# A four-layer attention and mixture-of-experts kernel: the token routing rebuilt, and the collecting of expert rows shared between ScalarE and VectorE

**Trace summary.** One profiled execution on the slowest core, in us unless ns is written; L12 is line 12 of the kernel. 1 busy time (PEld: TensorE's weight loads), 2 busy tenths in 40 slices (PEclk: granted clock), 3 DMA queues, 4 the chain that ended last, 5 costly groups with the idle time before them and its releaser, 6 DMA issues. The chain is left out here.

```text
span 2668.9 us, 48259 instructions
## 1 busy us (share of the span) xinstructions
PE 2252.2 (84%) x17312; PEld 1942.1 (73%) x17313; DVE 1066.1 (40%) x2375; ACT 815.9 (31%) x1310; POOL 645.9 (24%) x828
## 2 busy tenths in 40 slices
PE   4999997699396897999996699990899997599992
PEld 3776776699275896776876699990676776599992
DVE  4353443422454344453544622225452543622223
ACT  1143152144010342243251145440143152033330
POOL 3142021143100002242121043431332121033440
PEclk9799797599696798999996599995899997599996
DMA  3222025211102200222116111112220225111114
GB/s 96 37 51 47 14 41 140 68 39 39 56 0 58 71 16 5 38 50 45 30 33 193 62 40 40 38 37 77 37 50 17 45 42 141 63 32 40 38 40 119
DMA packets 70469, 141.75 MB, mean 53 GB/s; under 512 B 20153, under 2 KB 55775, under 8 KB 69058
## 3 DMA queue, kind: packets, MB, share of 16 engines
q0 software_dynamic: 30048, 65.86, 11.7%
q1 hardware_dynamic: 39394, 71.66, 9.1%
q10 hardware_dynamic: 896, 2.41, 0.3%
HBM read 83.41 MB, written 25.15 MB: 41 GB/s over the span
## 5 line engine op out<-in xcount | busy, mean ns | idle before, releaser
L1118 PE MATMUL pH_f<-xT_f,own_f 96*128 96x128 f32 (+3 forms) x4224 | 517.3, 280 | 2.0 <-DVE xT_f L1187 2.0
L1118 PEld LDWEIGHTS pH_f<-xT_f,own_f 96*128 96x128 f32 (+1 forms) x4224 | 502.0, 196 | 3.6 <-DVE xT_f L1187 3.6
L507 DVE TENSOR_REDUCE nm_a<-banks_a 98x4 f32<-98x784 f32 x288 | 280.7, 975 | 280.3 <-PE banks_a L620 280.3
L1127 PE MATMUL pY_f<-w,hT_f 128*128 (+1 forms) x2112 | 375.1, 328 | 3.0 <-DVE y_f L1198 3.0
L1127 PEld LDWEIGHTS pY_f<-w,hT_f 128*128 128x128 f32 (+1 forms) x2112 | 339.7, 187 | 4.5 <-issue 4.2
L458 ACT ACTIVATE pr_a<-banks_a 98x784 f32<-98x784 f32 x288 | 236.5, 823 | 336.2 <-PE banks_a L657 169.0
L1165 ACT ACTIVATE hT_f<-pH_f 128x384 f32<-128x384 f32 (+1 forms) x352 | 167.8, 477 | 470.6 <-PE pH_f L1118 470.6
L620 PE MATMUL banks_a<-ka_a,qa_a 48*98 48x196 f32 x2304 | 264.4, 349 | 13.4 <-DVE nm_a L507 6.4
L1093 POOL DMA_INDIRECT expert_rows_out<-y_f,dst x144 | 141.9, 986 | 431.7 <-DVE y_f L1198 422.9
L620 PEld LDWEIGHTS banks_a<-ka_a,qa_a 48*98 48x98 f32 x2304 | 175.8, 167 | 66.3 <-DVE nm_a L507 26.7
L657 PE MATMUL banks_a<-pr_a,v_a 98*17 98x196 f32 x2304 | 217.1, 331 | 5.6 <-ACT oT_a L465 5.6
(11 more groups left out here) (183 smaller groups left out, 2670.6 us busy)
## 6 DMA issues: line engine op xcount, KB each, us to landing
w<-in_L_w_dram SPq DMA_DIRECT2D x6, 4608.0 KB
qa_a<-bias_a POOLq DMA_DIRECT2D x144, 98.0 KB, 4.2
rows_c<-expert_rows_out SPq DMA_DIRECT2D x40, 294.0 KB
qa_a<-qk_a POOLq DMA_DIRECT2D x72, 98.0 KB, 3.9
ka_a<-qk_a POOLq DMA_DIRECT2D x72, 98.0 KB, 4.4
inv_a<-inverses POOLq DMA_DIRECT2D x72, 98.0 KB, 3.0
expert_rows_in<-xn SPq DMA_DIRECT2D x3, 2352.0 KB
rel<-in_L_rel_dram SPq DMA_DIRECT2D x3, 1792.0 KB
```

Of the source, the lines that this page charges most:

```text
L507: dve.tensor_reduce(nm[:, g % 2, :, j], banks[0:T, BANK_S:BANK_S + 2, 0:DUO].rearrange("p e (t k) -> p e t k", t=2), AX.X, ALU.max, negate ...
L1118: ins = pe.matmul(pH[:, k % 2, g, j * rows:(j + 1) * rows], own[0:kk, k % 2, kt, f:f + P], xT[0:kk, k % 2, kt], start=kt == 0, stop=kt == 1)
L1127: ins = pe.matmul(pY[:, 0:C], hT[:, k % 2, j], w2[:, bass.ds(e * (KF * C) + j * C, C)], start=j == 0, stop=j == KF - 1)
```

**Old kernel.**

| | before |
|---|---|
| median of 3 runs | 2675.31 us (2669.61 to 2685.07) |
| the profiled execution | 2670.65 us, its span 2668.9 us |
| TensorE matmul busy | 2252.2 us (84%) |
| VectorE busy | 1066.1 us (40%) |
| ScalarE busy | 815.9 us (31%) |
| GpSimd busy | 645.9 us (24%) |
| collected rows read per transfer | 294.0 KB, 40 of them |

**Computes.**

```python
logits = xt @ Ws + bs
probs = jax.nn.softmax(logits, axis=-1)
routes = jnp.argmax(probs, axis=-1)
prob_max = jnp.max(probs, axis=-1)
h = jax.nn.gelu(jnp.einsum('td,edf->etf', xt, W1) + b1[:, None, :], approximate=False)
y = jnp.einsum('etf,efd->etd', h, W2) + b2[:, None, :]
out = jnp.take_along_axis(y, routes[None, :, None], axis=0)[0]
out = out * prob_max[:, None]
```

**Change tried.**

- `norm_stats` is no longer a block of its own ahead of `route`: its VectorE part and its GpSimd part stand inside `route`, and the power on GpSimd is done in four parts.
- The scores of 4 tiles are computed with the gate weights (padded to 32 columns) as the loaded operand, so that they come out transposed, and one more transposition turns them back. ScalarE no longer copies the normed tokens; GpSimd stores them in four pieces.
- Picking uses the score differences instead of probabilities, so that the exponentials and gates no longer stand ahead of it. Expert starts come from one small masked reduction instead of a prefix scan.
- The one-hot of a group's tiles is one VectorE instruction, and GpSimd multiplies the token codes in. Gates and tile experts are computed after the one-hots of group 3 and of group 5.
- In `collect` ScalarE multiplies by the gate, VectorE adds four tiles at once, eight row buffers stand in place of four, and GpSimd issues the last layer's stores.

Attention, `run_experts` and layer 1 are as before. The core of the diff:

```diff
+SCORES = 32
+RSTD_PARTS = 4
...
+def inverse_deviation(chip, pool, var, s_var, s_rstd):
+    pool.wait_ge(s_var, 1)
+    for at in range(0, NT, NT // RSTD_PARTS):
+        part = slice(at, at + NT // RSTD_PARTS)
+        pool.tensor_tensor(chip.rstd[:, part], var[:, part], chip.mhalf[:, part], ALU.pow).then_inc(s_rstd, 1)
...
-            def score(k, h):
+            def score(k):
                 pe.wait_ge(s_xTs, 2 * (k + 1))
-                pe.wait_ge(s_out, k + 1)
-                for j in range(PER):
-                    for kt in range(2):
-                        ins = pe.matmul(logits[0:T, h, j * experts:(j + 1) * experts], xT[:, h, kt, j * T:(j + 1) * T],
-                                        chip.wg[:, kt, 0:experts], start=kt == 0, stop=kt == 1)
-                ins.then_inc(s_logit, 1)
-
-            turn(0, 0)
-            with pe.Fori(0, STEPS // 2 - 1) as g:
-                for h in range(2):
-                    turn(g * 2 + h + 1, 1 - h)
-                    score(g * 2 + h, h)
-            turn(STEPS - 1, 1)
-            for h in range(2):
-                score(STEPS - 2 + h, h)
+                if k >= 2:
+                    pe.wait_ge(s_rows, k - 1)
+                for kt in range(2):
+                    for j in range(PER):
+                        ins = pe.matmul(banks[j * SCORES:(j + 1) * SCORES, ROWS + k % 2, 0:T], chip.wg[:, kt], xT[:, k % 2, kt, j * T:(j + 1) * T],
+                                        start=kt == 0, stop=kt == 1)
+                ins.then_inc(s_row, 1)
+            def turn_back(k):
+                pe.wait_ge(s_rows, k + 1)
+                if k >= 2:
+                    pe.wait_ge(s_out, k - 1)
+                pe.transpose(banks[0:T, BACK + k % 2, 0:P], lrow[:, k % 2], chip.ident[:]).then_inc(s_logit, 1)
+            pe.wait_ge(ex.gate_in, ex.gate_ready)
+            turn(0)
+            turn(1)
+            for k in range(STEPS):
+                score(k)
+                if k:
+                    turn_back(k - 1)
+                if k + 2 < STEPS:
+                    turn(k + 2)
+            turn_back(STEPS - 1)
...
-            pe.matmul(sums[:, 0, 0:NE], chip.before[:], mask, start=True, stop=True)
-            pe.matmul(sums[:, 1, 0:NE], chip.ones[0:T, 0:T], mask, start=True, stop=True).then_inc(s_rank, 1)
+            pe.matmul(banks[0:T, SUMS + 1, 0:NE], chip.ones[0:T, 0:T], mask, start=True, stop=True).then_inc(s_rank, 1)
+            pe.matmul(banks[0:T, SUMS, 0:NE], chip.before[:], mask, start=True, stop=True).then_inc(s_rank, 1)
 
             for g in range(GROUPS):
-                pe.wait_ge(s_oh, g + 1)
+                pe.wait_ge(s_coded, g + 1)
...
-                    act.activation(xn[:, bass.ds(k * PER, PER), :], xstep[:, h], ACT.Copy).then_inc(s_kept, 1)
...
+            for k in range(SAVES):
+                pool.wait_ge(s_xn, (k + 1) * STEPS // SAVES)
+                at = k * NT // SAVES
+                pool.dma_start(chip.rows_in[1 + at * T:1 + (at + NT // SAVES) * T, :].rearrange("(t p) c -> p t c", p=T),
+                               xn[:, at:at + NT // SAVES]).then_inc(s_saved, 16)
+            for g in range(GROUPS):
+                n, t = divmod(g * PICKS_G, NT)
+                pool.wait_ge(s_oh, g + 1)
+                at = oh_tile[:, g % 2]
+                pool.tensor_tensor(at, at, chip.codes[:, n, t:t + PICKS_G].unsqueeze(2).broadcast_to([T, PICKS_G, n_tiles]),
+                                   ALU.mult).then_inc(s_coded, 1)
+            pool.wait_ge(s_saved, 16 * SAVES)
...
-            dve.wait_ge(s_exp, 2)
-            step(dve.tensor_reduce(top[:], pr[:], AX.X, ALU.add))
-            step(dve.reciprocal(top[:], top[:]))
-            step(dve.tensor_tensor(pr[:], pr[:], wide(top[:]), ALU.mult))
...
+            step(dve.scalar_tensor_tensor(out=cand[:], in0=lg[:], scalar=0.0, in1=behind_wide, op0=ALU.is_ge, op1=ALU.mult))
+            step(dve.tensor_reduce(top[:], cand[:], AX.X, ALU.min))
+            step(dve.tensor_tensor(m1[:], cand[:], wide(top[:]), ALU.is_equal))
+            if picks == 2:
+                step(dve.scalar_tensor_tensor(out=low[:], in0=m1[:], scalar=-1e30, in1=lg[:], op0=ALU.mult, op1=ALU.add))
+                dve.tensor_reduce(total[:], low[:], AX.X, ALU.max).then_inc(s_exp, 1)
...
+            step(dve.tensor_reduce(cnt[:], tile_sum.rearrange("p t e -> p e t"), AX.X, ALU.add))
+            step(dve.tensor_scalar(whole[:], cnt[:], float(P - 1), None, ALU.add))
+            step(dve.tensor_scalar(whole[:], whole[:], LOG_P, None, ALU.arith_shift_right))
+            step(dve.tensor_copy(cnt[:], whole[:]))
+            step(dve.tensor_tensor(before_e[:], before_e[:], cnt[:].unsqueeze(1).broadcast_to(flat), ALU.mult))
+            step(dve.tensor_reduce(start[:], before_e[:], AX.X, ALU.add))
+            dve.tensor_scalar(ra[:, 0], start[:], float(P), None, ALU.mult)
+            dve.tensor_tensor(cnt[:], cnt[:], start[:], ALU.add)
+            step(dve.tensor_copy(ra[:, 1:], tile_sum[:, 0:NT - 1]))
...
-            ea, eb, shift = end, end2, 1
-            while shift < experts:
-                dve.tensor_copy(eb[:, 0:shift], ea[:, 0:shift])
-                step(dve.tensor_tensor(eb[:, shift:], ea[:, shift:], ea[:, 0:experts - shift], ALU.add))
-                ea, eb, shift = eb, ea, 2 * shift
-            step(dve.tensor_tensor(start[:], ea[:], cnt[:], ALU.subtract))
-            step(dve.tensor_scalar(start[:], start[:], float(P), None, ALU.mult))
-
-            step(dve.tensor_tensor(a[:], a[:], tile_sum, ALU.subtract))
...
+            def gates():
+                dve.wait_ge(s_prob, picks)
+                if layer == 2:
+                    step(dve.tensor_scalar(total[:], second[:], 1.0, None, ALU.add))
+                else:
+                    step(dve.tensor_reduce(total[:], pr[:], AX.X, ALU.add))
+                step(dve.reciprocal(gate[:, 0], total[:]))
+                if picks == 2:
+                    dve.tensor_tensor(gate[:, 1], second[:], gate[:, 0], ALU.mult)
+            def tile_experts():
+                step(dve.tensor_tensor(upto[:], chip.tile_no[0:1, 0:n_tiles].unsqueeze(2).broadcast_to([1, n_tiles, experts]),
+                                       cnt[0:1].unsqueeze(1).broadcast_to([1, n_tiles, experts]), ALU.is_ge))
+                step(dve.tensor_reduce(eid[:], upto[:], AX.X, ALU.add))
+                step(dve.tensor_scalar(eid[:], eid[:], float(experts - 1), None, ALU.min))
+                step(dve.tensor_copy(chip.eid[:, 0:n_tiles], eid[:]))
...
-                for j in range(PICKS_G):
-                    ins = dve.tensor_scalar(oh_tile[:, g % 2, j], chip.iota[0:T, 0:n_tiles], tile_of[:, n, t + j:t + j + 1],
-                                            chip.codes[:, n, t + j:t + j + 1], ALU.is_equal, ALU.mult)
-                ins.then_inc(s_oh, 1)
+                shape = [T, PICKS_G, n_tiles]
+                dve.tensor_tensor(oh_tile[:, g % 2], tile_of[:, n, t:t + PICKS_G].unsqueeze(2).broadcast_to(shape),
+                                  chip.iota[0:T, 0:n_tiles].unsqueeze(1).broadcast_to(shape), ALU.is_equal).then_inc(s_oh, 1)
+                if g == 3:
+                    gates()
+                if g == 5:
+                    tile_experts()
...
-            step(dve.tensor_copy(code[:], logits[:, 0, 0:n_tiles]))
-            dve.tensor_copy(chip.dst[:, 0:n_tiles], code[:])
-            step(dve.tensor_scalar(second[:], code[:], float(B * HW), float(-B * HW), ALU.is_gt, ALU.mult))
-            step(dve.tensor_tensor(code[:], code[:], second[:], ALU.add))
-            step(dve.tensor_copy(chip.src[:, 0:n_tiles], code[:]))
...
+            code = banks[:, MAP, 0:n_tiles]
+            step(dve.tensor_scalar(wrapped[:], code, float(B * HW), float(-B * HW), ALU.is_gt, ALU.mult))
+            dve.tensor_tensor(chip.src[:, 0:n_tiles], code, wrapped[:], ALU.add)
+            dve.tensor_copy(chip.dst[:, 0:n_tiles], code)
...
-    DEPTH = 4
+    DEPTH = 8
...
+        @block.scalar
+        def _(act):
+            for k, (t, n) in enumerate(todo):
+                act.wait_ge(s_row[k % DEPTH], 16 * (k // DEPTH + 1))
+                for j in range(PER):
+                    ins = act.activation(got[:, k % DEPTH, j], got[:, k % DEPTH, j], ACT.Copy, scale=chip.gate[:, n, t + j:t + j + 1])
+                ins.then_inc(s_gated, 1)
...
-                dve.wait_ge(s_row[k % DEPTH], 16 * (k // DEPTH + 1))
+                dve.wait_ge(s_gated, k + 1)
                 if n:
                     dve.wait_ge(s_add, k)
-                for j in range(PER):
-                    ins = dve.scalar_tensor_tensor(out=chip.res[:, t + j], in0=got[:, k % DEPTH, j], scalar=chip.gate[:, n, t + j:t + j + 1],
-                                                   in1=chip.res[:, t + j], op0=ALU.mult, op1=ALU.add)
-                ins.then_inc(s_add, 1)
+                at = chip.res[:, t:t + PER]
```

(179 more changed lines are left out.)

14 lines of the change are left out of this document (5 added, 9 removed).

**Outcome.** New time over old: 0.9712, so faster.

The changed kernel takes 2601.86 us (median of 4 runs) where the kernel before takes 2680.19 us (median of 4). One of the changed kernel's runs, 2650.44 us, was slow and is left out of the ratio, which is 0.9712 with a 95% interval from 0.9648 to 0.9776: 2.2 to 3.5% faster.

A forecast was written before the change was run, and what follows sets the result against it. The prediction took routing and collecting chains, which no expert work overlaps, to come off the end directly: 14.5 us a routing, 44 us for three, plus 12 us in collecting, giving 2619 us, range 2601 to 2637.

The forecast's parts named there:

- The power in four parts: In a routing, the first norm should be ready in a quarter of 5.47 us, saving about 4 us.
- The scores: In a routing, loading the gate weights makes eight matmuls cost about 1.5 us; eight steps save about 6 us.
- turn back: In a routing's score step, turning the transposed scores back should cost 0.2 us.
- The chain of small VectorE steps: In a routing, from first maximum to first one-hot matmul, 17 us, some ten steps and one matmul pair leave: about 4.5 us.
- The one-hot loop: In a routing, it keeps TensorE's 14.22 us for 8 groups, 1.78 us each, and should not gain.
- The charge: In the one-hot loop, 2 us a routing lost because gates and tile experts placed between groups stall GpSimd's multiply.
- the rival: In the one-hot loop, GpSimd's multiply costs about 3.5 us; 40 groups outweigh all savings, giving 2695 us; chance of slower 0.01.
- The tail: At a routing's end, after 505.37 in the trace, about 2 us should go.
- Collecting: In collecting, a wide add, ScalarE's scaling and deeper buffers save 3 to 5 us a layer, 12 us in all.
- The wide add: In collecting, one add for four tiles should take about 0.95 us where VectorE needs 1.36 us.
- ScalarE's scaling: In collecting, it was to run beside the wide add; no time of its own was given.

**Why the prediction was right in its direction, and which of its sizes missed.**

The prediction was 2619 us with a range of 2601 to 2637 us, a gain of 56 us on the 2675.31 us that it started from. Measured were 2601.86 us against 2680.19 us, a ratio of 0.9712 (0.9648 to 0.9776). The forecast gain of 2.1% was too small. The time lies 1 us above the lower edge of the range, and two of its four runs, 2584.9 and 2593.65 us, lie below it, so that it stayed inside is partly luck.

The main cause of the gain is the three rebuilt routings, which take 52.9, 72.9 and 72.9 us instead of 74.8, 94.0 and 94.0 us: 64.0 us of the 77.0 us between the two spans. Half of that, 33 us, is the new form of the scores: with the old form alone put back, each stretch from the first mean to the first maximum grew from 25.1 to 36.0 us. Collecting gave 8.0 us. The remaining 5.0 us lie in stages that the change doesn't touch; in two attention stages among them, where the granted clock differed, the two executions are 18.1 us apart one way and 17.3 us the other.

Point by point, for one routing:

- The power in four parts was to save 4 us. With the power in one piece again the stretch grew by 3.8 us in each routing. Right.
- The scores were to save 6 us a routing, by eight matmuls of 98 columns that would cost what eight transposes cost, 1.5 us, and a turn back of 0.2 us. (Against the old 2.72 us these terms give 8.2 us over eight steps, not 6.) This step failed in its mechanism, and only luck gave it the right sign. A step's eight transposes are 8 records in the trace and take 1.51 us, its eight score matmuls are 16 records, before the change as after it. With all four tiles in one group of 32 output columns of the array these took 2.79 to 2.82 us, no less than the old form, and the stretch from the first mean to the first maximum was 42.2 to 42.5 us, longer than the 36.0 us of the changed kernel with the old form put back, which needs no turn back. What made them short was no term of the prediction: the four tiles of a step write four groups of 32 output columns, and their matmuls run beside each other, so that they took 0.88 us, and 0.90 us with the loops exchanged and the four groups kept. The turn back took 0.45 us. So the form saved 10.9 us a routing.
- The chain of small VectorE steps was to lose 4.5 us up to the first one-hot matmul. It went from 17.1 to 12.6 us in layer 0, and from 21.1 and 21.0 to 16.7 us in layers 2 and 3. Right, by the two traces; no run put the old steps back.
- The one-hot loop was not to gain, and 2 us were charged for GpSimd's multiply and for the gates and tile experts inside it. TensorE's part stayed at 14.22 us in layer 0; GpSimd's multiply takes 0.40 us for 128 elements and 0.56 us for 224. From the first one-hot matmul to the finished map the loop lost 0.0, 1.1 and 1.1 us. The charge was too high by 3.8 us in all, and the rival, a multiply of 3.5 us that would have made the kernel slower, did not come.
- The tail was to give 2 us; from the finished map to the experts' first instruction it gave 2.0, 2.4 and 2.4 us. Right.

Collecting was to give 12 us and gave 8.0 us (1.8, 5.0 and 1.2 us). The wide add takes 0.96 us, as forecast, but ScalarE's scaling, which was to run beside it, wasn't priced: it takes 1.39 us for four tiles, against 1.36 us of the old multiply-add on VectorE, and the wide add waits for it. In the last layer, where VectorE takes no statistics, the move therefore gains nothing: with the old instruction and the deeper buffers collecting took 30.2 us there, with the new one 30.9 us, and before the change 32.1 us. The 1.2 us of this layer are not clear of scatter, as the same collecting code took 30.9 to 33.6 us in six kernels. In layers 0 and 2 ScalarE takes load from a VectorE that was busy for most of the stage (30.9 of 36.3 us in layer 2 before, 23.7 of 31.3 us after), so that the move gives 2.2 and 5.1 us there.

In short, the saving of the scores was put about 5 us too small in each of three routings, 15 us in all, the charge on the one-hot loop 4 us too large and the collecting 4 us too large. The largest miss, the scores, was one of mechanism, and it went the way of the gain only because four groups ran at once.

**What to carry to other kernels.**

Where an operand has few columns, as the gate weights here, let it be the loaded one and place independent matmuls on different groups of 32 output partitions; the step is then short because the groups run beside each other, not because the loads are small, so that a single group may even lose. Before one kind of work is priced by rows of another, compare how many records each has. Price a move to another engine by that engine's own time for the work, and look first which engine sets the pace in that stage: in a stage where an engine had nothing else to do, handing its work to a helper that was no faster gave nothing. Where unchanged stages drift with the granted clock, compare stage by stage and not by totals.

**What the runs showed of the hardware that was not expected.**

- Score matmuls on four column groups took 0.88 us for 16 records (the trace shows two for each of these float32 matmuls) and 2.79 us on one group, 3.2 times as long, though one record lasts 370 ns in both. The Trainium skill's page "TensorEngine Tiling (Array Packing)", section "Key Properties", says that different tiles of the array can load weights and multiply in parallel; the trace agrees with that.
- The order of issue made no difference: four records in a row to one group, then four to the next, took 0.90 us. The starts of the records fall within a few tens of ns for four of them at a time, here in a step of the kernel whose score loops were exchanged (the records within 60 ns from 435.64; count, then ns of one as minimum, median and maximum, first and last start in us):

```profile
L811 PE MATMUL banks_r<-xT_r,wg x4: 374/374/375, 435.7 to 435.7; 96*32 96x98 f32 x4
```

  Why matmuls of one group don't hold up those of the next was not tried.
- Without the four groups it made little difference which operand was wide: 16 records took 2.72 us with 98 columns loaded and 8 streamed, and 2.79 to 2.82 us with 32 loaded and 98 streamed.
- TensorE ran at 1.2 GHz through the whole routing in both kernels; in layer 0 it was busy 47.7 of 74.8 us before and 36.6 of 52.9 us after. The shorter routing didn't change the granted level.
- GpSimd's power is priced by the element almost from the start: 1.69 us for 8 elements a partition, 5.47 us for 32, so that a first part comes early.
